# A graph-attention, mixture-of-experts and graph-convolution kernel: linear products of the attention in column tiles of the TensorE array

## The edit

The products with a transposed result are cut into two stationary tiles of 64 weight columns, one after the other, with results in the lower and the upper 64 partitions. The products with tokens in rows (iv and o) are cut into tiles of 32 tokens (3 blocks) by strips of 128 output columns (4 strips per half): 12 matmuls for each of the 8 steps over k in the place of one, spread over the four 32-partition places of the bank. Block r of strip r lies in the spare place (partitions 96 to 127) for r = 0, 1, 2; ScalarE (iv) or VectorE (o) brings these three blocks home with three copies of 32x128, behind a semaphore.

```diff
--- before.py
+++ after.py
@@ -261,6 +261,8 @@
         s_ta = sem("s_ta")
         s_o = sem("s_o")
         s_od = sem("s_od")
+        s_v2 = sem("s_v2")
+        s_home = sem("s_home")
         s_s = sem("s_s")
         s_sd = sem("s_sd")
         s_dve = sem("s_dve")
@@ -430,6 +432,28 @@
             cut = lambda v: v.rearrange("p (k w) -> p k w", w=D)
             return wt[:, 2 * u:2 * u + 2, :], cut(w_hi[u][:, :]), gcn_lo[:, 2 * u:2 * u + 2, :]
 
+        BLOCK, BLOCKS, SPARE = 32, 3, 3
+        STRIPS = HALF // P
+
+        def strip(r):
+
+            return slice(r * P, (r + 1) * P)
+
+        def strip_place(r, blk):
+
+            return SPARE if r == blk else blk
+
+        def place_rows(place):
+
+            return slice(BLOCK * place, BLOCK * (place + 1))
+
+        def strip_tiles():
+
+            queues = [[(r, blk) for r in range(STRIPS) for blk in range(BLOCKS) if strip_place(r, blk) == place]
+                      for place in range(4)]
+            opens, closes = [q[0] for q in queues], [q[-1] for q in queues]
+            return [(*q[i], q[i] in opens, q[i] in closes) for i in range(3) for q in queues]
+
         def wait_x_stage(eng, n):
             wait_taken(eng, (n, 0))
             wait_taken(eng, (n, 1))
@@ -663,7 +687,12 @@
 
                 act.wait_ge(s_o, 2 * m + hf + 1)
                 if m == LIV:
-                    nc.scalar.copy(v2[:, hf * HALF:(hf + 1) * HALF], obank[hf][0:N, :]).then_inc(s_od, 1)
+                    nc.scalar.copy(v2[:, hf * HALF:(hf + 1) * HALF], obank[hf][0:N, :]).then_inc(s_v2, 1)
+                    act.wait_ge(s_v2, hf + 1)
+                    for r in range(BLOCKS):
+                        last = nc.scalar.copy(v2[place_rows(r), hf * HALF + r * P:hf * HALF + (r + 1) * P],
+                                              obank[hf][place_rows(SPARE), strip(r)])
+                    last.then_inc(s_od, 1)
                     return
                 dst = q2T if m == LIQ else k2T if m == LIK else linT
                 for c in range(HC):
@@ -1054,6 +1083,10 @@
             for hf in range(2):
                 xs = x[:, hf * HALF:(hf + 1) * HALF]
                 dve.wait_ge(s_o, 2 * LO + hf + 1)
+                for r in range(BLOCKS):
+                    last = nc.vector.tensor_copy(obank[hf][place_rows(r), strip(r)], obank[hf][place_rows(SPARE), strip(r)])
+                last.then_inc(s_home, 1)
+                dve.wait_ge(s_home, hf + 1)
                 nc.vector.tensor_tensor(xs, xs, obank[hf][0:N, :], ALU.add).then_inc(s_od, 1)
                 dve.wait_ge(s_od, 2 * LO + hf + 1)
                 half_stats(hf)
@@ -1267,15 +1300,19 @@
                     if m == 0 and hf == 0:
                         pe.wait_ge(s_first, c + 1)
                     for k in range(KD):
-                        last = nc.tensor.matmul(b[:, c * N:(c + 1) * N], w[:, k, col:col + P],
-                                                src[:, k, :], start=(k == 0), stop=(k == KD - 1))
+                        for half in range(2):
+                            last = nc.tensor.matmul(b[DH * half:DH * (half + 1), c * N:(c + 1) * N],
+                                                    w[:, k, col + DH * half:col + DH * (half + 1)],
+                                                    src[:, k, :], start=(k == 0), stop=(k == KD - 1))
                 last.then_inc(s_o, 1)
 
             def linear_rows(b, hf, w, src):
 
                 for k in range(KD):
-                    last = nc.tensor.matmul(b[0:N, :], src[:, k, :], w[:, k, hf * HALF:(hf + 1) * HALF],
-                                            start=(k == 0), stop=(k == KD - 1))
+                    for r, blk, opens, closes in strip_tiles():
+                        last = nc.tensor.matmul(b[place_rows(strip_place(r, blk)), strip(r)], src[:, k, place_rows(blk)],
+                                                w[:, k, hf * HALF + r * P:hf * HALF + (r + 1) * P],
+                                                start=(k == 0 and opens), stop=(k == KD - 1 and closes))
                 last.then_inc(s_o, 1)
```

## The program it belongs to

```python
q = x @ wq.T + bq; k = x @ wk.T + bk; v = x @ wv.T + bv          # x: layernorm of the input, 96 x 1024
q2 = (q @ wiq.T + biq)...; k2 = (k @ wik.T + bik)...              # weights 1024 x 1024
v2 = (v @ wiv.T + biv).reshape(N, H, D).transpose(1, 0, 2)
scores = einsum('hnd,hmd->hnm', q2, k2) * scale + mask[None]
out = einsum('hnm,hmd->hnd', softmax(scores), v2).transpose(1, 0, 2).reshape(N, OUT_F)
x = x + out @ wo.T + bo
# then: x + 8 experts (top 2 of 8, 1024 -> 2736 -> 1024), x + graph convolution, x + int8 product
```

## Where the time went without the edit

| | us |
|---|---|
| time, median of 3 runs (lowest to highest) | 970.99 (969.96 to 971.5) |
| the profiled execution, its time / its span | 969.89 / 968.2 |
| PE busy / PE weight load busy | 922.4 / 691.1 |
| VectorE busy / ScalarE busy | 808.0 / 594.6 |
| attention layer, up to the last product of o, in the profile | 0 to 161.9 |

### Its profile

The page is one execution under the profiler, slowest core; times in us unless marked ns, Lnnn a source line. Parts: engine busy times, 40 slices in busy tenths (PEclk is TensorE's granted clock), DMA queues, the critical chain, the costliest instruction groups (busy, mean ns, idle before and its releaser), DMA issues.

```text
span 968.2 us, 13055 instructions
## 1 busy us (share of the span) xinstructions
PE 922.4 (95%) x4746; PEld 691.1 (71%) x4746; DVE 808.0 (83%) x615; ACT 594.6 (61%) x496; POOL 131.0 (14%) x198
## 2 busy tenths in 40 slices
PE   4799897999999999999999999999999999999995
PEld 4799863767766876787668666866686678667752
DVE  4774786678988897989898989898999889888964
ACT  0111055756867686768677766776687668676840
POOL 3650002012100210120011001100110010001100
PEclk9879998999999999999999999999999999999977
DMA  9999987788999899999999999999999989999500
GB/s 258 338 221 211 240 266 296 272 285 281 397 376 386 295 408 372 373 309 411 363 360 338 391 370 348 359 387 375 325 374 384 379 308 400 377 383 308 222 1 16
DMA packets 120090, 308.93 MB, mean 319 GB/s; under 512 B 10364, under 2 KB 47408, under 8 KB 120064
## 3 DMA queue, kind: packets, MB, share of 16 engines
q1 hardware_dynamic: 100832, 293.23, 84.9%
q10 hardware_dynamic: 15360, 14.68, 6.5%
q0 software_dynamic: 3872, 0.67, 0.5%
HBM read 307.80 MB, written 0.39 MB: 318 GB/s over the span
## 4 chain that ended last, share of the span: by engine, by line
PE 86%; DVE 6%; DMA 3%; ACT 2%; issue 1%; ACTq 1%; SPq 0%; DVEq 0%
PE bank L1431 47%; PE bank L1446 24%; PE bank L1270 5%; PE bank L1277 3%; DVE w_lo L1046 3%; DMA ring<-in_L_gnn_wiv_dram 1%; PE bank L1455 1%; DMA ring<-in_L_gnn_wk_dram 1%; PE bank L1416 1%; PE bank L1406 1%; PE bank L1563 1%; DMA ring<-in_L_gnn_wq_dram 1%; ACTq L649 1%; PE bank L1310 1%; DVE ring L971 0%
## 5 line engine op out<-in xcount | busy, mean ns | idle before, releaser
L1046 DVE TENSOR_TENSOR w_lo<-ring,w_hi 128x2048 fp32r<-128x2048 f32 (+3 forms) x288 | 593.9, 2094 | 85.8 <-ACT w_hi L712 85.4
L712 ACT CAST w_hi<-ring 128x2048 fp32r<-128x2048 f32 (+3 forms) x288 | 495.6, 1739 | 205.6 <-PE bank L1431 132.1
L1431 PE MATMUL bank<-w_hi,x_hi 128*96 128x512 f32 (+1 forms) x768 | 194.1, 375 | 0.0
L1431 PE MATMUL bank<-w_hi,x_lo 128*96 128x512 f32 (+1 forms) x768 | 190.9, 370 | 0.0
L1431 PE MATMUL bank<-w_lo,x_hi 128*96 128x512 f32 (+1 forms) x768 | 190.4, 370 | 0.0
L1431 PEld LDWEIGHTS bank<-w_hi,x_lo 128*96 128x96 f32 x768 | 123.7, 162 | 36.6
L1431 PEld LDWEIGHTS bank<-w_lo,x_hi 128*96 128x96 f32 x768 | 123.1, 162 | 36.5
L1431 PEld LDWEIGHTS bank<-w_hi,x_hi 128*96 128x96 f32 x768 | 119.6, 162 | 37.3 <-issue 5.0
L1446 PE MATMUL bank<-w_hi,h_hi 128*96 128x512 f32 (+1 forms) x340 | 94.2, 395 | 0.0
L1446 PE MATMUL bank<-w_hi,h_lo 128*96 128x512 f32 (+1 forms) x340 | 93.7, 394 | 0.0
L1446 PE MATMUL bank<-w_lo,h_hi 128*96 128x512 f32 (+1 forms) x340 | 93.6, 394 | 0.0
(11 more groups left out here) (212 smaller groups left out, 603.4 us busy)
## 6 DMA issues: line engine op xcount, KB each, us to landing
ring<-in_L_ffn_W_dram SPq DMA_DIRECT2D x144, 1024.0 KB, 8.1
ring<-in_L_ffn_Wg_dram SPq DMA_DIRECT2D x64, 1024.0 KB, 6.4
ring<-in_L_ffn_Wg_dram SPq DMA_DIRECT2D x32, 688.0 KB, 5.3
ring<-in_L_ffn_W_dram SPq DMA_DIRECT2D x32, 688.0 KB, 4.1
ring<-in_L_gnn_wo_dram SPq DMA_DIRECT2D x2, 2048.0 KB, 14.2
arena<-in_L_ffn_rhs_dram SPq DMA_DIRECT2D x8, 512.0 KB, 8.6
ring<-in_L_ffn_W_dram SPq DMA_DIRECT2D x8, 512.0 KB, 8.7
ring<-in_L_gnn_wq_dram ACTq DMA_DIRECT2D x16, 128.0 KB, 7.6
```

The costliest lines, as they stand in the source:

```text
L712: nc.scalar.copy(hi, raw).then_inc(s_hi, 1)
L1046: nc.vector.tensor_tensor(lo, raw, hi.bitcast(F32), ALU.subtract).then_inc(s_lo, 1)
L1431: last = nc.tensor.matmul((gate_banks, up_banks)[kind][hb][0:N, 0:w], xp[:, k, :], part[:, i, hb * w:(hb + 1) * w], start=False, stop=(par ...
```

## A guess before measuring

Weight loads bind until about 106 us, later VectorE's splits, copies, add and statistics. A gain of 0.4 us there plus 1.6 us for loads issued earlier makes 2 us: 969.0 us, range 964.0 to 976.5.

## Timing with the edit

Slower: a run takes 0.74% more time than it did.

The kernel with the change takes 978.43 us (median; 976.78 to 978.86), the kernel before 971.17 in the same comparison: ratio 1.0074, 95% interval 1.0056 to 1.0091. It is 7.3 us slower. The profiled execution took 978.86 us, its span is 977.1 us; before they were 969.89 and 968.2.

A forecast was written before the change was run, and what follows sets the result against it.

The forecast's parts named there:

- Loads bind until about 106 us, so faster q, k, v products add idle time: Start of the kernel: weight loads, not TensorE, bind until about 106 us; faster q, k, v products mostly add idle time.
- The 140 ns a record: Transposed products before the change: pace read from the profile, against 46 ns in values over probabilities with 64-column tiles.
- 46 ns a record in the pairs: Transposed products in 64-column tiles: twice the records at 46 ns, a half falling from 8.94 to about 5.9 us.
- Some loads issue earlier: Weight loads behind the q, k, v products: some issued a little earlier, 1.6 us allowed.
- A row product falls from 13.9 to 11.5 us, issue allowed for: Products iv and o: four places at once stream in about 10.5 us, say 11.5 with issue, from 13.9.
- the allowance of 1 us for issue: Row products iv and o: issue raises the forecast length from about 10.5 to 11.5 us.
- The value product ends earlier: Product iv: ends earlier, but VectorE takes the probabilities behind its weight transpose, which moves by only about 0.8 us.
- Three copies cost VectorE about 0.7 us per half: Before the add of x: three new copies per half, estimated at 0.7 us together, like one 96x512 add.
- Even a short o product gains little, since VectorE ends its splits at about 159: Layernorm: o could end near 158.5, VectorE is busy until 159.57; statistics end near 163.0 against 163.4, 0.4 us gained.
- the forecast gain: Whole kernel: 2 us, from 0.4 us at add and statistics and 1.6 us for loads issued earlier.
- The strongest way to slower: Row products: 32-column tiles also take 46 ns a record, 17.7 us instead of 13.9; 979 us; slower in all 0.27.

## Afterwards

### Why the prediction was wrong

The main cause: TensorE ran out of instructions. Each row product (values iv, output o) in twelve tiles per step is 384 matmul records with a weight load each, 768 instructions, that the array could do in 10.7 us. The program arrives in blocks of about 256 instructions through the DMA engines that weights keep full (DMA share 1.06 during the product with iv), and TensorE uses a block in 3.7 us. It stood idle 10.7 us in the two row products, in gaps of 0.2 to 4.7 us, and behind the two longest of these gaps it ran a burst at a lower granted clock (0.73 and 0.57), which cost some 3 us more. Two runs show the cause from both sides: with six tiles per step (the same columns, places and tile size, half the instructions) the product with o took 10.7 us instead of 17.1 and the kernel 970.08 us, a ratio of 1.0004 (0.9989 to 1.0018) to the kernel before, which took 969.50 beside it; with the weight loads around it cut down, the unchanged twelve tiles did the product with iv in 10.69 us instead of 19.3, without a gap. With the row products in tiles and the pairs of 64 columns undone the whole loss stayed, 978.41 us.

The packets of the instruction queue tell what the time went into. In the changed kernel the packet that ends the longest gap started 5.7 us after TensorE had gone on to the block before, moved for 1.1 us, and TensorE worked again 1.6 us after it had landed: 8.4 us for a block that lasts 3.7. With the loads cut down the packets started 0.2 to 0.3 us after the same places of the program were passed. So what the busy DMA engines add is the wait before the packet starts. That TensorE's passing into a block is what asks for the next one is read from these times; no run tests it alone.

The Trainium skill, "Runtime: NRT & Kernel Launch", section "Instruction fetch mechanics", says that an engine's program is refilled in 16 KiB blocks of 256 instructions. The trace agrees: ten more packets, 0.17 MB, for 2700 more instructions, and bursts of 128 matmuls with 128 weight loads. The same section calls the cost of crossing a block "mostly hidden". It was hidden in the kernel before (no wait called issue, which is idle time in which TensorE waits for nothing that the profile shows, from 100 to 170 us) and, with the loads cut down, in the product with iv; in the changed kernel the crossings in the two row products cost up to 4.7 us each, and the measurement decides.

Point by point:

- "Loads bind until about 106 us, so faster q, k, v products add idle time": right. The pairs of 64 columns took a half from 8.94 us (granted clock 0.81; 7.36 us for one at full clock) to 5.50, and pairs alone left the kernel at 968.82 us, ratio 0.9989 (0.9967 to 1.0011). The 140 ns a record that the prediction set against its 46 was thus read in a stretch of lowered clock; at full clock it was 115.
- "46 ns a record in the pairs": right, 43 ns (5.50 us over 128).
- "Some loads issue earlier": right, iv's first half landed at 104.2 instead of 106.3 us, and the iv product started 4.3 us earlier.
- "A row product falls from 13.9 to 11.5 us, issue allowed for": this is the step that failed, and in it the allowance of 1 us for issue. The streaming was sized rightly (10.5 forecast): 10.7 us wherever instructions were there. That tiles overlap is also what the Trainium skill says ("TensorEngine Tiling (Array Packing)", section "Tiling Modes", Key Properties), and 28 ns a record agrees. What was missing is the supply of instructions, three blocks per product: idle time of 6.6 us in iv and 4.1 in o, and with the bursts at lower clock behind it 19.3 us for iv and 17.1 for o.
- "The value product ends earlier": it ended 1.2 us later, so that ScalarE's copies came onto the path too: 0.59 and three of 0.26 us stand in the chain ahead of its taking of the probabilities, and the o product started 2.1 us later instead of 0.8 earlier.
- "Three copies cost VectorE about 0.7 us per half": too low, 0.98 from the first copy to the add.
- "Even a short o product gains little, since VectorE ends its splits at about 159": right that VectorE comes last, though it was free earlier. With six tiles o was over at 155.7 us and VectorE free at 156.6; add and statistics ended 2 us earlier than before, as much as the prediction hoped for in all, and the kernel's time still did not move, because the first expert product took 13.76 us instead of 12.60 and the next ones were slower too. So the forecast gain was not there even with row products as short as forecast.
- The strongest way to slower was named with 979 us and the right length (17.7 us a row product), but with another mechanism: a steady 46 ns for every record of 32 columns. At full clock the records came every 28 to 29 ns, in bursts, and the mean of 44 ns (17.1 us over 384) is the doing of the gaps and of the last burst at lower clock. That its time of 979 us is near the measured 978.43 is chance.

The terms on the path add up to 6.2 us: 2.1 for the later start of o, 3.1 for its length, 1.0 for copies. The profiled executions lie 8.9 us apart (the medians 7.3), and the rest is there before 232 us, in the first expert products. The first of them took 14.02 us instead of 12.60, at a mean granted clock of 0.79 against 0.89. That was also so where the kernel was not slower (14.04 us with the pairs alone, 13.76 with six tiles), and with the loads cut down it was not (12.72). TensorE had been idle 5.3 us ahead of it in the changed kernel, 4.3 before and with the pairs alone, 8.5 with six tiles, 5.3 with the loads cut down, so the length of that wait alone does not order these times. What sets them is open.

### What to carry to other kernels

Cutting a matmul into smaller concurrent tiles multiplies instructions; when the tiles are quick, ask how long TensorE takes for 256 instructions (here 3.7 us) and whether the DMA engines that bring the next ones are full. Cut along the direction that keeps the streamed part long: six tiles of 384 and 128 columns used the array just as well as twelve of 128. And look for "issue" in the chain with bursts of equal record counts between: here it was the mark of this wait. When they appear, read the granted clock of the bursts behind the gaps too.

### What the runs showed of the hardware that was not expected

- Instruction blocks come late under load: with the DMA share at 1.06, gaps of 1.7 and 4.7 us behind bursts of 3.7 us or less; with it at 0.95 to 1.03 over the burst ahead, 1.3 to 2.5 us; with it at 0.52 and then 0.01, none over three blocks.
- In the row products of the changed kernel a gap ended 1.3 to 1.7 us after a packet of the instruction queue had landed; the packet itself took 1.0 to 1.1 us.
- Behind gaps of 1.59 and 1.67 us the granted clock was 1.00; in the burst behind 4.70 us it was 0.73, and behind 2.51 us, the second gap in the o product, 0.57.
- TensorE sustained one 32-column float32 record with its weight load every 28 ns over 384 records, in four places; with 64 columns and 96 streamed ones it was 43 ns.
- A copy of 32x128 float32 from PSUM took 0.26 us on ScalarE and 0.30 on VectorE, so that three on VectorE (0.98) cost more than the add of 96x512 (0.69) behind them.
